# Context average, mixing layer and banded front as one software pipeline, norm orders changed elsewhere

## The diff under test

- The context average ("ema"), the mixing layer ("mix") and the banded front ("win") become one loop over six slots. In slot k the engines work on group k of the first, group k-1 of the second and group k-2 of the third. The three have buffers for their normed groups, and statistics, of their own, and PSUM is divided among them: banks 0 and 1 for mix, 2 to 5 for win, 6 and 7 for the summary rows.
- The norm of the context average's first group stands inside the recurrence's last steps.
- The rotary projections of a group share one bank for each plain and turned pair, with two banks in use in turn, and the row bias of the banded attention is added in the slot's order.
- In the other fronts the statistics of the next group's norm stand ahead of the wait for the turning of the present one, and only the apply stands behind it.
- In the experts' front the norm runs two groups ahead of the routing: its statistics stand behind the routing weights, its apply ahead of the copy of those weights.
- The products of zeros are gone. The first product that goes into an accumulating bank opens it, and waits for `x_done` itself.
- In the last block the scaling ahead of the rounding goes from VectorE to ScalarE (an Identity activation with scale and bias); the subtraction that follows stays on VectorE.

```diff
...
+        def layernorm_stats_vector(dve, o, s, g):
+
+            dve.wait_ge(S["x_done"], B * (s - 1) + g * GB + GB)
+            norm_stats_vector(dve, o, lambda j: x[:, g * GB + j, :])
+
+        def layernorm_apply_vector(dve, s, g):
+
+            norm_apply_vector(dve, s, g, lambda j: x[:, g * GB + j, :], lambda j: h[:, j, :], "h_ready")
+
         def layernorm_vector(dve, o, s, g):
 
-            if s:
-                dve.wait_ge(S["x_done"], B * (s - 1) + g * GB + GB)
-            norm_vector(dve, o, s, g, lambda j: x[:, g * GB + j, :], lambda j: h[:, j, :], "h_ready")
+            layernorm_stats_vector(dve, o, s, g)
+            layernorm_apply_vector(dve, s, g)
 
         def next_layernorm_vector(dve, o, s, g):
 
+            layernorm_stats_vector(dve, o, s, g + 1)
             dve.wait_ge(S["hT_psum"], (turned(s) * G + g) * KC + KC)
-            layernorm_vector(dve, o, s, g + 1)
+            layernorm_apply_vector(dve, s, g + 1)
...
             added(G - 2)
             gate_halved(G - 1)
+            ema_stats_vector(dve, o, 0)
             out_stats_of(G - 1)
             summary_vector(dve, o)
             out_normed(G - 1)
             gated(G - 1)
+            head_apply_vector(dve, "ema", 0)
             added(G - 1)
 
         def rwkv_gpsimd(pool, o):
...
+            head_root_gpsimd(pool, o, "ema", 0)
             out_root(G - 1)
...
+        HEAD_SLOTS = G + 2
+
+        def head_order(*kinds):
+
+            return [(kind, k - back) for k in range(HEAD_SLOTS) for back, kind in kinds if 0 <= k - back < G]
+
+        HEAD_NORMS = [("ema", 0)] + [n for n in head_order((0, "ema"), (1, "mix"), (2, "win"), (0, "ema again"))
+                                     if n != ("ema", 0)]
+        HEAD_APPLIED = head_order((0, "ema"), (1, "mix"), (2, "win"))
+        HEAD_TURNED = head_order((1, "mix"), (2, "win"))
...
+        mix_hT = W_A[:, 0:KC * N].rearrange("p (c n) -> p c n", c=KC)
+        mix_h = W_A[:, KC * N:KC * N + GB * D].rearrange("p (j d) -> p j d", j=GB)
+        win_h = W_A[:, KC * N + GB * D:KC * N + 2 * GB * D].rearrange("p (j d) -> p j d", j=GB)
+        HEAD_BUFFERS = {"ema": h, "mix": mix_h, "win": win_h}
...
 
-            def norm(g):
-                layernorm_vector(dve, o, s, g)
+            def norm(g, first=False):
+                layernorm_stats_vector(dve, o, s, g)
+                if not first:
+                    dve.wait_ge(S["hT_psum"], (turned(s) * G + g) * KC)
+                layernorm_apply_vector(dve, s, g)
...
+            def ema_summed(g):
+                dve.wait_ge(S["h_ready"], head_applied("ema", g))
+                dve.wait_ge(S["sum_psum"], g + 1)
+                pairs = h[:, :, :].rearrange("p (i j) d -> p i (j d)", i=2)
+                dve.tensor_tensor(pairs, pairs, ps[:, 6:8, :], ALU.add).then_inc(o.sem, o.one())
+                dve.wait_ge(o.sem, o.now())
+                head_stats_vector(dve, o, "ema again", lambda j: h[:, j, :])
+
+            def ema_centred(g):
+                dve.wait_ge(S["ln_stats"], head_norm("ema again", g))
+                for j in range(GB):
+                    ins = dve.scalar_tensor_tensor(h[:, j, :], h[:, j, :], mv[:, j, 0:1], wide_of("gamma"), ALU.subtract,
+                                                   ALU.mult)
+                ins.then_inc(S["ema_y"], 1)
+
+            def ema_added(g):
+                dve.wait_ge(S["ema_y"], g + 1)
+                dve.wait_ge(S["ema_beta"], g + 1)
+                dve.wait_ge(S["ln_rstd"], head_norm("ema again", g))
+                for j in range(GB):
+                    xb = x[:, g * GB + j, :]
+                    ins = dve.scalar_tensor_tensor(xb, h[:, j, :], rstd[:, j:j + 1], xb, ALU.mult, ALU.add)
+                ins.then_inc(S["ema_added"], 1)
+
+            def mix_added_to_x(g, pair):
+                dve.wait_ge(S["mix_out"], g * 2 + (pair + 1))
+                add_to_x(dve, g, pair, bank2(pair)).then_inc(S["x_done"], GB)
+
...
+            for k in range(HEAD_SLOTS):
+                if 0 < k < G:
+                    ema_stats_vector(dve, o, k)
+                head_when(mix_stats, k - 1)
+                head_when(win_stats, k - 2)
+                if 0 < k < G:
+                    head_apply_vector(dve, "ema", k)
+                head_when(mix_norm, k - 1)
+                head_when(win_norm, k - 2)
+                head_when(ema_summed, k)
+                head_when(win_sums, k - 2)
+                head_when(ema_centred, k)
+                head_when(win_rope, k - 2, 0)
+                head_when(ema_added, k)
+                head_when(mix_added_to_x, k - 1, 0)
+                head_when(win_rope, k - 2, 1)
+                head_when(mix_added_to_x, k - 1, 1)
+                head_when(win_rope, k - 2, 2)
...
+            for k in range(HEAD_SLOTS):
+                head_when(mix_turned, k - 1)
+                head_when(win_turned, k - 2)
+                head_when(win_values, k - 2)
...
+            def summary_spread(g):
+                if g == 0:
+                    pe.wait_ge(S["sum_dve"], 6)
+                    pe.wait_ge(S["x_done"], B)
+                else:
+                    pe.wait_ge(S["ema_y"], g)
+                for j in range(GB):
+                    b = g * GB + j
+                    ins = pe.matmul(bank2(6 + j // 2)[:, j % 2, :], ident[0:B, b:b + 1].to_broadcast([B, P]), summary,
+                                    start=True, stop=True)
+                ins.then_inc(S["sum_psum"], 1)
+
+            def factors():
+                pe.wait_ge(S["f0_loaded"], 16)
+                for r in range(8):
+                    ins = pe.matmul(ps[:, 4, :], ident, factor(r), start=(r == 0), stop=(r == 7))
+                ins.then_inc(S["factors_psum"], 1)
+
+            def mix_turn(g):
+                pe.wait_ge(S["h_ready"], head_applied("mix", g))
+                pe.wait_ge(S["x_done"], mix_added(g - 1) if g else B)
                 for c in range(KC):
                     for j in range(GB):
-                        ins = pe.matmul(ps[:, c, j * WIN_T:(j + 1) * WIN_T], h[:, j, c * P:(c + 1) * P],
+                        ins = pe.transpose(ps[:, c, j * T:(j + 1) * T], mix_h[:, j, c * P:(c + 1) * P], ident)
+                    ins.then_inc(S["hT_psum"], 1)
+
+            def mix_product(g, pair):
+                if g == 0:
+                    pe.wait_ge(S["factors_summed"], 1)
+                    pe.wait_ge(S["rows_loaded"], 16 * 2)
+                pe.wait_ge(S["hT_ready"], head_turned("mix", g))
+                out_pair(pe, pair, lambda j, c: mix_hT[:, c, (2 * pair + j) * T:(2 * pair + j + 1) * T],
+                         lambda c: weight[:, c, :], row("ffn0")[0:1, :]).then_inc(S["mix_out"], 1)
+
...
+            for k in range(HEAD_SLOTS):
+                if k == 0:
+                    summary_spread(0)
+                    factors()
+                head_when(mix_turn, k - 1)
+                head_when(win_turn_late, k - 2)
+                head_when(mix_product, k - 1, 0)
+                head_when(win_columns, k - 2, 0)
+                head_when(mix_product, k - 1, 1)
+                head_when(win_columns, k - 2, 1)
+                if k + 1 < G:
+                    summary_spread(k + 1)
+                head_when(win_columns, k - 2, 2)
+                head_when(win_rows, k - 2)
...
+            def ema_beta(k):
+
+                pool.wait_ge(S["h_ready"], head_applied("win", k - 2) if k >= 2 else head_applied("mix", k - 1) if k else
+                             head_applied("ema", 0))
+                xg = x[:, k * GB:(k + 1) * GB, :]
+                pool.tensor_tensor(xg, xg, over(wide_of("beta"), 1, GB), ALU.add).then_inc(S["ema_beta"], 1)
+
+            def slot(k):
+                if 0 < k < G:
+                    head_root_gpsimd(pool, o, "ema", k)
+                head_when(lambda g: head_root_gpsimd(pool, o, "mix", g), k - 1)
+                head_when(lambda g: head_root_gpsimd(pool, o, "win", g), k - 2)
+                head_when(ema_beta, k)
+                head_when(lambda g: head_root_gpsimd(pool, o, "ema again", g), k)
+
+            pool.wait_ge(S["rows_loaded"], 16 * 2)
+            slot(0)
...
 
+                if following is not None:
+                    layernorm_stats_vector(dve, o, 5, following)
                 for pair in range(2):
                     dve.wait_ge(S["moe_sh_out"], g * 2 + (pair + 1))
                     for j in (2 * pair, 2 * pair + 1):
                         dve.scalar_tensor_tensor(xb, bank2(6 + pair)[:, j % 2, :], shg[:, j:j + 1], xb, ALU.mult,
                                                  ALU.add).then_inc(o.sem, o.one())
 
+                if following is not None:
+                    dve.wait_ge(S["hT_psum"], hT_count(5, following - 1))
+                    layernorm_apply_vector(dve, 5, following)
                 dve.wait_ge(S["moe_wT"], g + 1)
```

(141 more changed lines are left out.)

121 lines of the change are left out of this document (60 added, 61 removed).

## The program it belongs to

```python
x = x + rwkv(layernorm(x))                      # recurrence (L0_attn)
# context average (L0_xattn)
Z = layernorm(x)
y = Z + mean_t(decayed_sums(ctx @ W_in.T + b_in) @ W_out.T + b_out)   # summary: one row per batch
x = x + (y - mean(y)) / sqrt(var(y) + eps) * gamma + beta
# mixing layer (L0_ffn): eight factors, summed
x = x + einsum('btd,rde->bte', layernorm(x), factors) / sqrt(8) + bias
# banded attention (L1_attn): rotary q and k, scaled by sigmoid(sum |h|)
h = layernorm(x); q, k, v = projections(h); x = x + attention(q, k, v) @ Wo + bo
...
# mixture of 64 experts, 8 chosen per token, and one shared expert (L1_ffn)
x = x + experts(layernorm(x))
...
# linear attention, memory readout and a gated layer with 8 bit activations (L3)
```

## Where the time went without the edit

| | before |
|---|---|
| time, median of 3 runs | 2152.47 us (2152.3 to 2152.78) |
| time of the profiled execution | 2151.51 us |
| its span in the trace | 2149.7 us |
| TensorE busy | 1750.7 us (81%) |
| VectorE busy | 1416.3 us (66%) |
| ScalarE busy | 875.5 us (41%) |
| GpSimd busy | 571.1 us (27%) |
| chain that ended last | TensorE 66%, VectorE 15%, issue 9%, ScalarE 7%, GpSimd 3% |
| mean granted TensorE clock | 0.891 |

### One profiled run, no edit

The page is one execution under the profiler, slowest core; times in us unless marked ns, Lnnn a source line. Parts: engine busy times, 40 slices in busy tenths (PEclk is TensorE's granted clock), DMA queues, the critical chain, the costliest instruction groups (busy, mean ns, idle before and its releaser), DMA issues.

```text
span 2149.7 us, 32483 instructions
## 1 busy us (share of the span) xinstructions
PE 1750.7 (81%) x11103; PEld 1296.5 (60%) x11114; DVE 1416.3 (66%) x2586; ACT 875.5 (41%) x1935; POOL 571.1 (27%) x575
## 2 busy tenths in 40 slices
PE   6885688799996799999999997895115899887864
PEld 3463466467763488887888884574113788755542
DVE  5987468599995565565556656798885422237886
ACT  3430127288893233332333330495232344343443
POOL 0003122333321354544455441231103200012111
PEclk9985799999997799999999998998556999989986
DMA  6000000000000244343333410000002000010000
GB/s 267 1 0 0 5 0 1 20 29 0 0 1 32 71 107 116 102 112 93 101 104 108 114 44 0 2 2 26 0 0 78 1 0 0 19 60 1 11 10 20
DMA packets 25964, 89.23 MB, mean 42 GB/s; under 512 B 5348, under 2 KB 5862, under 8 KB 23974
## 3 DMA queue, kind: packets, MB, share of 16 engines
q1 hardware_dynamic: 25894, 88.31, 13.7%
HBM read 85.16 MB, written 2.62 MB: 41 GB/s over the span
## 4 chain that ended last, share of the span: by engine, by line
PE 66%; DVE 15%; issue 9%; ACT 7%; POOL 3%; DMA 0%; DVEq 0%; POOLq 0%; ACTq 0%; SPq 0%
PE ps L1907 17%; PE ps L1920 8%; PE ps L319 4%; PE ps L1079 4%; PE ps L2239 4%; PE ps L2220 4%; PE ps L673 4%; PE ps L1088 3%; PE ps L1110 3%; ACT WORK L1252 3%; PE ps L1129 2%; PE ps L1487 1%; PE ps L741 1%; DVE h L254 1%; PE ps L303 1%
## 5 line engine op out<-in xcount | busy, mean ns | idle before, releaser
L1907 PE MATMUL ps<-hT_all,moe_cut 128*128 x1536 | 381.6, 397 | 0.0
L1907 PEld LDWEIGHTS ps<-hT_all,moe_cut 128*128 128x128 f32 x1536 | 281.6, 189 | 62.0 <-issue 3.0
L1252 ACT ACTIVATE WORK<-WORK 128x64 f32<-128x64 f32 (+1 forms) x896 | 250.8, 363 | 18.1 <-DVE WORK L1167 18.1
L1944 POOL TENSOR_TENSOR moe_cut<-bits,ones 128x512 fp32r<-128x512 f32 (+1 forms) x128 | 138.6, 1083 | 287.0 <-PE ps L1920 197.6
L1920 PEld LDWEIGHTS ps<-moe_cut,moe_in_cut 128*128 128x128 f32 x1536 | 199.6, 188 | 14.0 <-DVE moe_in_cut L1799 2.9
L1920 PE MATMUL ps<-moe_cut,moe_in_cut 128*128 128x256 f32 x1536 | 202.6, 281 | 2.5 <-DVE moe_in_cut L1799 2.5
L1799 DVE TENSOR_TENSOR moe_in_cut<-WORK,moe_in_cut 128x512 fp32r<-128x512 f32 x128 | 143.8, 1123 | 87.9 <-ACT moe_in_cut L1838 87.9
L1079 PE MATMUL ps<-WORK 128*128 128x512 f32 x320 | 169.2, 615 | 11.5 <-POOL WORK L1298 8.9
L1792 DVE TENSOR_TENSOR WORK<-WORK 128x512 f32<-128x512 f32 x128 | 88.7, 693 | 129.6 <-ACT WORK L1836 129.6
L1838 ACT CAST moe_in_cut<-WORK 128x512 fp32r<-128x512 f32 x128 | 79.4, 621 | 204.5 <-DVE WORK L1796 204.5
L1836 ACT ACTIVATE WORK<-ps 128x512 f32<-128x512 f32 x128 | 76.6, 598 | 183.7 <-PE ps L1907 182.3
(11 more groups left out here) (376 smaller groups left out, 3620.8 us busy)
## 6 DMA issues: line engine op xcount, KB each, us to landing
WORK<-moe_wT SPq DMA_DIRECT2D x128, 256.0 KB, 3.8
bits<-moe_weights SPq DMA_DIRECT2D x64, 384.0 KB, 4.3
WORK<-w_in SPq DMA_DIRECT2D x4, 1024.0 KB, 7.0
LATE<-w3f SPq DMA_DIRECT2D x1, 3072.0 KB, 11.9
ctx<-ctx_in SPq DMA_DIRECT2D x1, 2048.0 KB, 17.3
LATE<-f SPq DMA_DIRECT2D x1, 2048.0 KB, 22.4
ctxT<-ctxT_in SPq DMA_DIRECT2D x1, 2048.0 KB, 30.1
out<-x SPq DMA_DIRECT2D x4, 512.0 KB, 2.6
```

Of the source, the lines that this page charges most:

```text
L1252: ins = act.activation(row_of, row_of, ACT.Exp, bias=att_max[:, k % 4, a:a + 1])
L1907: ins = pe.matmul(ps[:, bank, :], cut[:, a, first:first + P], hT_parts[b][:, c, bass.ds(at, N)], start=(c == 0 and (a, b) == (0, 1)), stop ...
L1944: pool.tensor_tensor(high, moe_slot[n][:, part], ones[:, 0:1].to_broadcast([P, width]), ALU.mult)\
```

## Expected

The prediction took three successive stages to be limited by turns of different engines, with TensorE's about 110 us remaining once overlapped. Gains of 26 + 10 + 11 + 2 = 49 us gave 2104 us, range 2086 to 2124 us.

## Timing with the edit

| | before | after |
|---|---|---|
| time, median of 4 runs | 2152.39 us (2151.77 to 2152.78) | 2100.80 us (2098.39 to 2110.74) |
| time of the profiled execution | 2151.51 us | 2098.39 us |
| its span | 2149.7 us | 2096.6 us |
| TensorE, VectorE busy | 1750.7, 1416.3 us | 1744.1, 1393.5 us |
| ScalarE, GpSimd busy | 875.5, 571.1 us | 894.1, 572.2 us |

The account below looks back on a forecast made before the run.

Parts of the forecast that it names:

- The pipeline: Context average, mixing layer and banded front: overlapped, the stretch takes 136 us instead of 162, a gain of 26 us.
- The norm two groups ahead in the experts' front: Experts' front: statistics, root wait and apply run while TensorE works; 3.5 of 6.2 us for each of three groups, 10 us.
- The products of zeros: Experts' halves: removal gains 7.2 us ahead of the first, nothing running beside them, and 4 at the second; 11 us together.
- The scaling on ScalarE: Last block: 11.9 us leaves VectorE, but each piece crosses to ScalarE and back on its row's chain; counted 2 us.
- The other fronts: Fronts other than the experts': the new norm order counted as nothing, since TensorE's projections cover the norm there.
- The way to a slower kernel that the forecast named: Pipeline takes 162 us or more at low clock; last block's handovers cost 16 x 2 us; about 2160 us; slower: chance 0.03.

## Review

### Why the total was right and its parts were not

The kernel became 51.6 us faster, from 2152.4 to 2100.8 us, because engines wait less for one another in six places, while their busy time hardly changed; no place gave over a quarter of it. By the stages of the two traces the part with the 64 experts has the most, 26.3 us (12.7 in its front, by the norm two groups ahead, and 3.7 and 9.9 at its two halves, by the products of zeros that are gone); then come the pipeline of the three stages with 12.5, the front of the layer of two experts ("top-two") with 9.3, and the last block, with the scaling on ScalarE, with 8.3. Undone alone, the norm orders outside the pipeline cost 27.5 us of the median, the products of zeros 12.7, the pipeline 9.6 and the scaling 5.2. Runs of one kernel lie some 10 us apart, so the last two rest on the stages and not on the medians.

- **The pipeline was forecast at 26 us and gave 12.5.** The three stages did overlap: from the recurrence's last addition to the first masked score 148.3 us became 135.8, and with the three stages one after the other again, and the rest of the change kept, they took 151.3. The step that failed is the size of what the forecast allowed beside TensorE's old busy time: it put 26 us beside 110 for a stretch that began 14 us earlier, which comes to 122 us from the recurrence's last addition on. There TensorE is busy 107.0 us (101.8 before) and idle 28.8. In each of the two full slots TensorE waits for VectorE's norms, 6.81 and 7.06 us, and comes back at the lower of its two clock levels: the turning takes 1.97 us and not 1.09, and in the first of the two the first five groups of products cost 5.98 us more (0.88, 1.55, 0.95, 1.79 and 0.81) until the clock is back. With products that nobody reads in the gaps, and nothing else changed, the stretch took 119.1 us at a mean clock of 0.94 instead of 0.76, and the kernel 2087.4 us. So the idle gaps and the clock behind them are the cause of what was missing. The Trainium skill, TensorE: Matmul & The Clock Gate, section Loop structure matters more than you think, says that the loop nest decides whether matmuls stay warm; these runs agree, with a mean clock of 0.76 for the same work when its gaps stand idle and 0.94 when they are filled. The forecast wrote of a low clock and still took TensorE's old busy time as a bound; the old stages had idle gaps as well, but only two long ones, of 27.9 and 8.0 us, where the slots have one each.
- **The norm two groups ahead in the experts' front was forecast at 10 us and gave 12.7.** The reason was right: the statistics and the wait for the root no longer lie between two routings. The apply still does (2.95 us between the first two), but it follows the additions after 0.30 us. The front went from 70.4 to 57.7 us, and back to 71.1 with the old order.
- **The products of zeros were forecast at 11 us, as 7.2 and 4, and gave 13.6, as 3.7 and 9.9.** The sum was close by luck, since the split was wrong both ways. The forecast had nothing running beside the zeros at the first half, but the routing weights' way through DRAM does: it ends only 3.7 us ahead of the first weighted product as it came with the zeros, and no more can be won there. At the second half, with the zeros put back, they stood behind a wait for the additions to `x` (3.13 us), took 6.93 us, hardly less than the 7.16 of the first half, and left the next 24 products at 7.50 us instead of 5.75: the better clock that the forecast gave them was not there.
- **The scaling on ScalarE was forecast at 2 us and gave 8.3.** The step that failed is the price of the handovers, some 10 of the 11.9 us that left VectorE: VectorE waits 5.7 us in all for the scaled rows, and in the chain that ended last it has 10 us less of this stage while ScalarE has only 2.7 us more. With the scaling put back on VectorE the stage took 235.7 us instead of 225.4.
- **The other fronts were forecast at nothing, as TensorE's projections cover the norm there; the top-two front gave 9.3 us.** In the front of the attention that follows the banded one TensorE has 6.6 us of work a group, and the period was 6.8 us before and after: there the reason holds. In the top-two layer the turning takes up to 2 us and the product by eight columns 2.4 to 3.6 us a group, and the norm set the period, 10.7 us a group before and 7.0 after.
- **The way to a slower kernel that the forecast named** (slots that wait for one another at a low clock, dear handovers in the last block) showed its first half only: idle gaps and low clock took some 16.7 us of what the pipeline could give, and 12.5 were left.

So it was luck that the forecast of 2104 us came within 3 us: an excess of 13.5 us on the pipeline, and 3.9 us more in the recurrence, stood against a lack of 2.7, 2.6, 6.3 and 9.3 us elsewhere. The 3.9 us of the recurrence are explained in part: the change puts the statistics of the context average's first norm ahead of the recurrence's own last ones on VectorE, which came 1.8 us later for it (155.60 to 157.39 us of the span). That is not the whole: with the three stages one after the other and that norm out of the recurrence it still took 171.4 us, against 168.9 before, and in kernels that have the norm there it took 170.8 to 173.7. The rest stays open.

### What to carry to other kernels

An overlap is priced by the clock that TensorE will have in it, not by its busy time before: a gap of 6.8 us in a slot cost 6 us more in the products behind it, and filling the gaps with products that nobody reads gave 16.7 us of a stretch of 135.8, though the whole of that execution kept only 4.5 and the median of four runs 13.4. Before a front is counted as covered, look at what TensorE does per group in that very front: three fronts had the same new order, and only the one in which TensorE had the fewest products a group, 3 us behind the turning, gained from it. And what is taken off a start pays up to the next wait that ends there, so look for the second one: 7.2 us of zeros gave 3.7 where a transfer ended behind them, and 6.9 us gave 9.9 where they stood between two full stretches.

### What the hardware showed

- VectorE's apply (four tensor_scalar of 128 x 256, SBUF to SBUF) takes 1.38 us by itself and 3.39 us when GpSimd's subtraction of 128 x 1024 (2.34 us) starts just ahead of it. One of the four instructions then takes 2.42 us and the others 0.40 us as when alone (0.41). The new order of the top-two front parted the two in two of the three groups where they had met. The Trainium skill, SBUF — State Buffer, section Who interferes with whom, says that such an instruction, when it runs in a 2-port mode, and a GpSimd one lock each other out, and that the one that comes second blocks until the other is done. The trace agrees with such a block: the apply lost 2.01 us beside the subtraction's 2.34, all of it in one instruction. That the apply runs in such a mode is not shown here.
- Runs of the same code were unequal, and the longer ones had the lower mean granted clock. Those of the kernel with spare products went from 2079.0 us at a mean clock of 0.911 to 2099.9 us at 0.899, those of the changed kernel from 2093.4 at 0.899 to 2110.7 at 0.891. Stages read from a trace told more than a difference of medians of a few us.
